# Projections, norms and self outputs in single pieces between score products, in a fused gated attention block on one core

## What was changed

The hooks that ran a whole stage at one step are replaced by lists of pieces with a step each, counted from the start of instance m - 1 (a negative step lies in the instance ahead of it). Each tile of a projection has a step for TensorE, and a step for the engine that empties it; norms, parts and rests have their own. The counts that TensorE waits for follow the order of emptying. The sum of the rotation and the rest of the keys (X = 1) go from VectorE to GpSimd, and the first parts of a self instance from VectorE to ScalarE. The loads of the third batch's context and of inputs 2 and 3 are issued ahead of the stacks of instance 1, and the fourth context's right behind them. A self output is split into pieces in the same way. Instances 0 and 1 are still projected in one run before the first score product.

```diff
     HOOKS = {}
-    for n in range(NI):
+
+    def hook(n, step, *what):
+        a = n * UNITS + step
+        HOOKS.setdefault((a // UNITS, a // STEPS % NG, a % STEPS), []).append(what)
+
+    CROSS_STEPS = [("stats", 0, -34), ("norm", 1, -20), ("norm", 0, -16), ("tile", 2, -12), ("empty", 2, -12), ("tile", 0, -11),
+        ("empty", 0, -11), ("tile", 3, -10), ("empty", 3, -10), ("tile", 1, -6), ("empty", 1, -6), ("tile", 4, -5),
+        ("empty", 4, -5), ("tile", 5, -5), ("empty", 5, -5), ("tile", 6, -4), ("empty", 6, -4), ("part0", 0, -3),
+        ("part1", 0, 1), ("rest", 0, 1), ("empty", 8, 2), ("tile", 8, 2), ("part2", 0, 2), ("tile", 7, 3),
+        ("empty", 7, 3), ("part0", 1, 3), ("rest", 1, 4), ("tile", 9, 5), ("empty", 9, 5), ("part1", 1, 7),
+        ("part2", 1, 10)]
+    SELF_STEPS = [("stats", 0, -28), ("norm", 0, -21), ("norm", 1, -20), ("tile", 0, -14), ("empty", 0, -14), ("tile", 1, -9),
+        ("empty", 1, -8), ("tile", 4, -4), ("empty", 2, -3), ("empty", 4, -3), ("tile", 2, -3), ("tile", 3, -2),
+        ("empty", 3, -2), ("tile", 5, -1), ("empty", 5, 0), ("sum", 0, 1), ("tile", 6, 2), ("empty", 6, 2),
+        ("sum", 1, 2), ("tile", 7, 5), ("empty", 7, 5), ("part0", 0, 5), ("rest", 0, 5), ("tile", 8, 7),
+        ("empty", 8, 7), ("rest", 1, 8), ("part2", 1, 8), ("part0", 1, 10), ("part1", 0, 14), ("part2", 0, 14),
+        ("part1", 1, 16)]
+    FA_STEPS = [("fatile", 0, 12), ("faempty", 0, 12), ("faempty", 1, 15), ("fatile", 1, 15), ("faempty", 2, 19), ("fatile", 2, 19),
+        ("fatile", 3, 23), ("faempty", 3, 23), ("fastats", 0, 32), ("nf", 0, 43)]
+
+    SELF_NO = {m: sum(k_ == "s" for k_, _ in INST[:m + 1]) for m in range(NI)}
+    for n in range(1, NI):
         m = n + 1
-        if 2 <= m < NI:
-            HOOKS.setdefault((n, 0, 11), []).append(("stats", m))
-            HOOKS.setdefault((n, 1, 3), []).append(("norm0", m))
-            HOOKS.setdefault((n, 1, 5), []).append(("norm1", m))
-            HOOKS.setdefault((n, 1, 7), []).append(("proj", m))
-            HOOKS.setdefault((n, 1, 9), []).append(("second", m))
-        if n and INST[n - 1][0] == "s":
-            HOOKS.setdefault((n, 0, 13), []).append(("fa", INST[n - 1][1]))
-            HOOKS.setdefault((n, 1, 12), []).append(("nf", INST[n - 1][1]))
+        if m < NI:
+            for what, i, step in (CROSS_STEPS if INST[m][0] == "c" else SELF_STEPS):
+                hook(n, step, what, m, i)
+        if INST[n - 1][0] == "s":
+            for what, i, step in FA_STEPS:
+                hook(n, step, what, INST[n - 1][1], i)
...
         if s_ == AT_MAX and u_ // STEPS + 1 < GROUPS:
             SLOTS.append(("turned", u_ // STEPS + 1))
-        for stage_, m_ in HOOKS.get((n_, g_, s_), []):
-            if stage_ in ("proj", "fa"):
-                take_stage(stage_, m_)
+        for what_, m_, i_ in HOOKS.get((n_, g_, s_), []):
+            if what_ in ("tile", "fatile"):
+                SLOTS.append(("proj" if what_ == "tile" else "fa", m_, i_))
     SLOT = {key: k for k, key in enumerate(SLOTS)}
 
     FILLED, EMPTIED, done = {}, {}, {"A": 0, "V": 0}
+    EMPTYING = [key for key in SLOTS if key[0] == "proj" and key[1] < 2]
+    for a_ in range(NI * UNITS):
+        EMPTYING.extend(("proj" if what_ == "empty" else "fa", m_, i_)
+                        for what_, m_, i_ in HOOKS.get((a_ // UNITS, a_ // STEPS % NG, a_ % STEPS), [])
+                        if what_ in ("empty", "faempty"))
     for key in SLOTS:
         if key[0] in ("proj", "fa"):
-            who = OWNER[kind_of(key[0], key[1])][key[2]]
-            done[who] += 1
             FILLED[key] = len(FILLED) + 1
-            EMPTIED[key] = (who, done[who])
+    for key in EMPTYING:
+        who = OWNER[kind_of(key[0], key[1])][key[2]]
+        done[who] += 1
+        EMPTIED[key] = (who, done[who])
+    assert set(FILLED) == set(EMPTIED)
...
             stack(0)
-            stack(1)
             next_ctx(2)
             load_x(2)
             load_x(3)
+            stack(1)
+            next_ctx(3)
...
+            def rotated_sum(m, X):
+                pool.wait_ge(s_rot[X], SELF_NO[m])
+                link(pool.tensor_tensor(qk[X][:], qk[X][:], rb[X], ALU.add))
+                pool.sem_inc(s_sum[X], 1)
+
+            def rest(m, X):
+                pool.wait_ge(s_p0[X], m + 1)
+                link(pool.tensor_tensor(qk[X][:], qk[X][:], parts[X][:, 0], ALU.subtract))
+                pool.sem_inc(s_r0[X], 1)
+
+            def third_part(m, X):
+                pool.wait_ge(s_p1[X], m + 1)
+                link(pool.tensor_tensor(parts[X][:, 2], qk[X][:], parts[X][:, 1], ALU.subtract))
+                pool.sem_inc(s_spl[X], 1)
...
-                        for stage, m in HOOKS.get((n, g, s), []):
-                            if stage == "stats":
+                        for what, m, i in HOOKS.get((n, g, s), []):
+                            if what == "stats":
                                 stats(m)
-                            elif stage == "proj":
-                                split(m)
-                            elif stage == "fa":
+                            elif what == "sum":
+                                rotated_sum(m, i)
+                            elif what == "rest":
+                                rest(m, i)
+                            elif what == "part2":
+                                third_part(m, i)
+                            elif what == "fastats":
                                 row_scale(m, "y")
...
-            def first_part(m, X, key):
-                act.wait_ge(s_ta, EMPTIED[key][1])
+            def first_part(m, X):
+                if INST[m][0] == "c":
+                    act.wait_ge(s_ta, EMPTIED["proj", m, 5 + 2 * X][1])
+                else:
+                    act.wait_ge(s_sum[X], SELF_NO[m])
                 ge(act, s_scr[X], m * SCR[X])
                 nc.scalar.activation(parts[X][:, 0], qk[X][:], ACT.Copy).then_inc(s_p0[X], 1)
...
                             max_turned(gi + 1)
                         if s == AT_ROWS and gi + 1 < GROUPS:
                             max_rows(gi + 1)
-                        for stage, m in HOOKS.get((n, g, s), []):
-                            if stage == "norm0":
-                                normalise(m, 0)
-                            elif stage == "norm1":
-                                normalise(m, 1)
-                            elif stage == "proj":
-                                project(m)
-                            elif stage == "second":
-                                second_part(m, 1)
-                            elif stage == "fa":
-                                turned_attention(m)
+                        for what, m, i in HOOKS.get((n, g, s), []):
+                            if what == "norm":
+                                normalise(m, i)
+                            elif what == "empty" and OWNER[INST[m][0]][i] == "A":
+                                (cross_tile if INST[m][0] == "c" else self_tile)(m, i)
+                            elif what == "part0":
+                                first_part(m, i)
+                            elif what == "part1":
+                                second_part(m, i)
+                            elif what == "faempty" and OWNER["fa"][i] == "A":
+                                turned_attention(m, i)
             copy_values(GROUPS - 1)
 
...
-            def rotate(m, X):
-                ge(dve, s_spl[X], m)
-                t = 2 + 3 * X
-                e = full(("proj", m, t))
-                mark(V.tensor_tensor(qk[X][:, 0, :], e, rope_sb[:, 0, :], ALU.mult))
-                V.tensor_tensor(qk[X][:, 1, :], e, rope_sb[:, 1, :], ALU.mult).then_inc(s_tv, 1)
-                o = full(("proj", m, t + 1))
-                mark(V.scalar_tensor_tensor(out=rb[X][:, 0, :], in0=o, scalar=-1.0, in1=rope_sb[:, 1, :],
-                                            op0=ALU.mult, op1=ALU.mult))
-                V.tensor_tensor(rb[X][:, 1, :], o, rope_sb[:, 0, :], ALU.mult).then_inc(s_tv, 1)
-                settle()
-                dve.wait_ge(s_tv, EMPTIED["proj", m, t + 1][1])
+            def cross_values(m, h):
+                if h == 0:
+                    ge(dve, s_pv, (m - 1) * KTS)
+                v = full(("proj", m, 8 + h)).rearrange("p (t h d) -> p t h d", t=2, h=NH)
+                for t in range(2):
+                    ins = V.tensor_tensor(vp[m % 2][:, 2 * h + t, :, 0:DH], v[:, t],
+                                          bv_bc[:].rearrange("p (h d) -> p h d", h=NH), ALU.add)
+                    if t:
+                        ins.then_inc(s_tv, 1)
+                    else:
+                        mark(ins)
+                if h:
+                    dve.wait_ge(s_tv, EMPTIED["proj", m, 9][1])
+                    ready(s_vp)
+
+            def rotate(m, X, half):
+                t = 2 + 3 * X + half
+                if half == 0:
+                    ge(dve, s_spl[X], m)
```

(123 more changed lines are left out.)

## The computation

```python
# x, ctx: [4, 512, 256], 16 heads of 16; the same for each of the 4 batches
def xattn(query, key, value):                      # cross attention
    q = split(query @ wq.T + bq); k = split(key @ wk.T + bk); v = split(value @ wv.T + bv)
    return join(softmax(q @ k^T / sqrt(16)) @ v)
def ffn(src):
    q = split(src @ Wq); k = split(src @ Wk_c @ Wk); v = split(src @ Wv_c @ Wv)
    q = rope(q); k = rope(k)                       # x1*cos - x2*sin, x1*sin + x2*cos
    sa = join(softmax(q @ k^T / sqrt(16)) @ v) @ Wo
    y = rmsnorm(src + sa, norm1_w)
    # then a shared SwiGLU net and a routed one (top 2 of 8 experts), added to y
    return rmsnorm(y + shared(y) + routed(y), norm2_w)
x = x + tanh(g_xattn) * xattn(layernorm(x), ctx, ctx)
x = x + tanh(g_ffn) * ffn(layernorm(x))
```

## The kernel as it stood

| | before |
|---|---|
| median of 3 runs | 829.59 us |
| the profiled execution | 824.33 us |
| its span | 822.6 us |
| TensorE (PE) busy | 749.8 us, 91% |
| VectorE (DVE) busy | 535.7 us, 65% |
| ScalarE (ACT) busy | 415.6 us, 51% |
| GpSimd (POOL) busy | 191.1 us, 23% |
| granted TensorE clock, mean | 0.975 |

### Profiler output for the unedited kernel

How to read it: one execution, slowest core, us unless ns; L and a number is a source line. 1 busy time by engine, 2 the same in 40 slices (tenths; PEclk the granted TensorE clock), 3 DMA queues, 4 the chain that set the end, 5 groups by cost and what they waited for, 6 DMA issues and landing times.

```text
span 822.6 us, 10575 instructions
## 1 busy us (share of the span) xinstructions
PE 749.8 (91%) x3606; PEld 344.0 (42%) x3606; DVE 535.7 (65%) x797; ACT 415.6 (51%) x760; POOL 191.1 (23%) x326
## 2 busy tenths in 40 slices
PE   2978999999999799799889879998999999999994
PEld 2522334234333233234322423422654666448883
DVE  3477884885887887887798788791438312532664
ACT  2626778777775677476567647677211122222000
POOL 2440112303302312301220230010101741400564
PEclk9978999999999999899999999999999999999998
DMA  6492241550540631341153034102300572100011
GB/s 199 141 233 76 60 135 40 154 153 31 165 129 1 186 77 35 118 114 39 39 155 78 1 116 116 40 1 91 116 0 14 204 276 68 61 0 2 26 39 39
DMA packets 51318, 73.33 MB, mean 89 GB/s; under 512 B 6977, under 2 KB 42305, under 8 KB 51265
## 3 DMA queue, kind: packets, MB, share of 16 engines
q1 hardware_dynamic: 47936, 63.93, 27.6%
q0 software_dynamic: 2816, 8.46, 2.7%
q10 hardware_dynamic: 512, 0.26, 0.1%
HBM read 45.04 MB, written 27.33 MB: 88 GB/s over the span
## 4 chain that ended last, share of the span: by engine, by line
PE 65%; DVE 14%; ACT 5%; DMA 5%; POOL 4%; issue 3%; SPq 2%; ACTq 0%; DVEq 0%; POOLq 0%
PE ps L1356 30%; PE ps L1474 11%; PE ps L1494 11%; PE ps L1446 9%; DVE negm L1027 5%; PE ps L1351 2%; DMA w<-scrk 2%; POOL scrf L667 2%; DVE qk L952 2%; ACT hS L811 2%; ACT rows L738 1%; DVE bst L931 1%; PE ps L1462 1%; DMA scrk<-mix 1%; PE ps L1454 1%
## 5 line engine op out<-in xcount | busy, mean ns | idle before, releaser
L1027 DVE TENSOR_REDUCE negm<-ps 128x2 f32<-128x1024 f32 x256 | 301.8, 1222 | 48.4 <-PE ps L1446 43.3
L811 ACT ACTIVATE hS<-ps 128x512 f32<-128x512 f32 x512 | 274.7, 599 | 102.8 <-PE ps L1494 101.1
L1446 PE MATMUL ps<-w 96*128 96x512 bf16 x512 | 159.3, 394 | 19.4 <-DVE hS L1046 11.3
L1494 PE MATMUL ps<-w 98*128 98x512 bf16 x512 | 163.8, 391 | 6.5 <-ACT hS L811 3.0
L1474 PE MATMUL ps<-hS,mix 128*17 128x512 f32 x1024 | 137.8, 610 | 0.2
L1494 PEld LDWEIGHTS ps<-w 98*128 98x128 bf16 x512 | 40.5, 98 | 161.7 <-ACT hS L811 83.4
L1446 PEld LDWEIGHTS ps<-w 96*128 96x128 bf16 x512 | 48.4, 100 | 78.8 <-DVE negm L1027 16.7
L1212 DVE SCALAR_TENSOR_TENSOR ctxs<-qk,ps 128x512 f32<-128x512 f32 x32 | 22.0, 688 | 73.0 <-ACT qk L845 72.5
L845 ACT ACTIVATE qk<-ps 128x512 f32<-128x512 f32 x32 | 19.1, 597 | 82.5 <-PE ps L1356 78.6
L1356 PE MATMUL ps<-w,hS 128*128 x256 | 55.7, 380 | 2.0 <-issue 2.0
L1356 PEld LDWEIGHTS ps<-w,hS 128*128 128x128 f32 x256 | 48.6, 190 | 9.3 <-issue 2.8
(11 more groups left out here) (206 smaller groups left out, 866.5 us busy)
## 6 DMA issues: line engine op xcount, KB each, us to landing
w<-scrq SPq DMA_DIRECT2D x32, 384.0 KB, 4.1
scrq<-mix SPq DMA_DIRECT2D x16, 384.0 KB, 3.3
scrk<-mix SPq DMA_DIRECT2D x24, 256.0 KB, 2.2
scrq<-mix SPq DMA_DIRECT2D x24, 256.0 KB, 2.7
w<-scrk SPq DMA_DIRECT2D x32, 192.0 KB, 4.5
w<-scrk SPq DMA_DIRECT2D x32, 128.0 KB, 4.4
w<-in_L_ffn_W_experts_dram SPq DMA_DIRECT2D x8, 512.0 KB, 8.1
mix<-scrf SPq DMA_DIRECT2D x4, 528.0 KB, 6.6
```

The source lines that it names most:

```text
L811: nc.scalar.activation(prob[:, kt % PROB_SLOTS, s % HG, :], slot_bank(("unit", u)), ACT.Exp, scale=SC).then_inc(s_exp, 1)
L1027: V.tensor_reduce(negm[:, gi % 2, 2 * t2:2 * t2 + 2, h], ps[:, bank:bank + 2, :], AX.X, ALU.max, negate=True).then_inc(s_re, 1)
L1446: last = MM(ps[:, bank + t, :], qs[0:STK, g, h, tt * P:(tt + 1) * P], ks[0:STK, g, h, :], start=True, stop=True)
L1494: MM(take(("unit", u)), ks[:, g, h, kt * P:(kt + 1) * P], qs[:, g, h, :], start=True, stop=True).then_inc(s_sT, 1)
```

## On the chip

Change in run time: -2.5%.

The changed kernel takes 808.62 us (806.7 to 809.7, 4 runs) against 829.07 us of the kernel before in the same job: ratio 0.9748, 95% interval 0.9718 to 0.9778, or 20.5 us less. The profiled execution has a span of 804.8 us against 822.6.

The account below looks back on a forecast made before the run. The prediction took TensorE to set the pace where the change acts: 829.6 less 22 us of idle time, less 5 for the clock, plus 3 of new waits, gives 806 us, 8 times in 10 between 794 and 823.

Parts of the forecast that it names:

- That TensorE sets the pace and that its idle time is what can be won: Attention work, 80 to 570 us: TensorE is busy 458.38 of 490 us at clock 0.98, with 31.6 us idle.
- Two thirds of the idle time back, 22 us, less 3 us of new waits, so 19 net: Attention work: about two thirds of TensorE's 31.6 us idle comes back, 22 us, against 3 us of new small waits.
- That all six projections and the outputs gain: Six spread projections and three outputs, some 70 tiles: tiles go between score products, which TensorE does while a copy runs.
- That an earlier start helps by earlier stacks: Projections: the parts start some 20 steps earlier, so the stacks are loaded sooner; no size of its own given.
- That 6.8 us less of VectorE's work in each self projection helps: Each self projection: two sums, two first parts and the rest, 2 x 1.23 + 2 x 0.69 + 2.92 = 6.8 us, leave VectorE.
- VectorE's own cost of the rest of the keys: End of a self projection on VectorE: the rest is counted at 2.92 us within the 6.8 us.
- 5 us back from the clock: Attention work: the lower clock costs some 10 us (0.02 of 490), and half of that, 5 us, comes back.
- The way to the other side: Some 70 tiles: misplaced pieces stall in-order engines, 0.6 us each, giving about 840 us; chance of slower 0.10.

## Review

### Why the prediction was right

The forecast was 806 us (794 to 823), and 808.6 us was measured.

**Main cause.** The kernel became faster because TensorE's waits at the four self projections went away. Between the first and the last score product of the kernel before, these four waits stand at every self projection (total in us, times, longest):

```profile
PE ps L1446 <- DVE hS L1046: 11.3, 4, 2.9
PE ps L1356 <- ACT nT L770: 3.5, 4, 0.9
PE ps L1407 <- ACT cT L772: 3.1, 4, 0.8
...
PE ps L1411 <- DVE qk L984: 2.4, 4, 0.6
```

The first is for a place in the ring of the maxima, behind VectorE's late head outputs; the next two are for ScalarE's copies of tiles just made, and the last is for VectorE's rotation. Of these 20.3 us, 1.9 are left in the kernel after, so that 18.4 of the 19.6 us of idle time that it saves are theirs. Two moves did this together, each with about half if the steps are counted first: tiles between score products, and the sums, first parts and rest of the keys taken off VectorE. With the new steps alone the kernel took 817.2 us (ratio to the kernel before 0.9863), with the moved work alone 842.9 us (1.0193), with both 808.6 us (0.9748). With both, but only the self projections put back into one run, it took 819.6 us (0.9923); with only the cross projections put back 809.1 us (0.9783), with only the outputs put back 809.3 us (0.9777). The 819.6 us overstate what the run costs: of the 14.8 us that this kernel's loop (first to last score product) is longer, 5.9 come from a place where GpSimd's work, as arranged there, holds up VectorE.

**That TensorE sets the pace and that its idle time is what can be won: right.** Between the first and the last score product its idle time fell from 31.6 to 12.0 us while its busy time stayed (472.8 and 473.1), and the loop became 19.4 us shorter.

**Two thirds of the idle time back, 22 us, less 3 us of new waits, so 19 net: the size was right, in part by luck.** It was 19.6 us. The forecast spread it over six projections and the outputs, and it came almost whole from the four self projections.

**That all six projections and the outputs gain: this step failed.** The two cross projections gained nothing by the starts of the score products: of the eight attention instances, the first three take 175.2 us before and 176.6 after, without the head of the first self projection that now lies in them. In their run of ten tiles before, TensorE never waited for a copy; the waits of 0.9, 0.8, 0.6 and 2.8 us each come four times, at the self projections alone. The three outputs gave some 2 us of the loop.

**That an earlier start helps by earlier stacks: open.** With the early start, the early loads, the outputs in pieces and the work moved off VectorE, but each projection's tiles in one run, the kernel took 820.0 us, 1.1% faster than the kernel before (0.3 to 1.9%). The early start was not tried by itself.

**That 6.8 us less of VectorE's work in each self projection helps: only with the steps.** Each in its own kernel:

| steps | work on VectorE | work on GpSimd and ScalarE |
|---|---|---|
| as before, one run | 504.1 us | 518.1 us |
| as changed, pieces | 495.4 us | 484.7 us |

(the loop from the first to the last score product; by the times of whole executions the ratios to the kernel before are 1, 1.0193, 0.9863 and 0.9748). In a run the move costs 14 us: a sum takes GpSimd 2.35 us where VectorE takes 1.23, five GpSimd operations of 2.12 to 2.35 us stand in a row for 11.6 us, and ScalarE waits for them between its exponentials, so that TensorE waits 12.1 us for exponentials. Spread over some 15 steps, GpSimd has time for them and VectorE is back at the maxima, and the same move brings 10.7 us. The prediction counted the relief of VectorE as a plain gain. It also took 2.92 us for VectorE's own cost of the rest of the keys: that subtraction takes 1.23 us, and the other 1.69 were GpSimd holding it up (below). They stood right ahead of the largest wait, so that by an estimate (4 times 1.69) 6.8 of its 11.3 us go back to this collision; whether moving the rest of the keys alone would have removed it was not tried. The Trainium skill, page "GPSIMD Engine Reference", section 3.1, puts a tensor_tensor addition of 2048 elements on GpSimd at 1.96 times VectorE's time; this case's rows, of 1024 elements, agree, with 2.35 to 1.23 us, 1.91 times.

**5 us back from the clock: paid back elsewhere.** This is the main reason why the sum, about 24 us, is larger than the 20.5 measured. Before, TensorE ran at 1.2 GHz, half of full speed, in a short stretch behind each self projection. The first line is the window that holds nearly all of the longest, with a mean clock of 0.52 (us, busy time of PE PEld DVE ACT POOL, PEclk, DMA share, GB/s); in the timeline, one step's value products took 1.91 us there and 1.05 once the full clock was back:

```profile
342.00:348.60 6.60, 6.00 (x18) 1.32 (x18) 4.09 (x5) 3.73 (x7) 2.13 (x1) 0.52 0.37 123
```
```profile
343.56 1.91 PE L1474 MATMUL ps<-hS,mix 128*17 128x512 f32 x8
...
348.70 1.05 PE L1474 MATMUL ps<-hS,mix 128*17 128x512 f32 x8
```

Behind the start-up, the four stretches before come to 17.0 us, with TensorE busy for 16.0 of them, and the loop after has none: up to 8 us could come back. Yet TensorE's busy time did not fall. The larger part of what took its place is in the rows. In the run of tiles, the products of the keys (L1407) and of the first half of the values (L1411) of a self projection, which use 64 rows each, ran at the same time; their starts are 0.02 us apart:

```profile
406.08 0.66 PE L1407 MATMUL ps<-cT,fkv 64*128 64x512 f32 x1 [0.78 <-ACT cT L772]
406.10 0.70 PE L1411 MATMUL ps<-fkv,cT 64*128 64x256 f32 x2
...
407.01 1.02 PE L1407 MATMUL ps<-cT,fkv 64*128 64x512 f32 x2
408.63 1.13 PE L1411 MATMUL ps<-fkv,cT 64*128 64x256 f32 x4 [0.59 <-DVE qk L984]
```

After, each stands alone between score products:

```profile
309.49 1.12 PE L1482 MATMUL ps<-cT,fkv 64*128 64x512 f32 x2
...
316.16 1.13 PE L1487 MATMUL ps<-fkv,cT 64*128 64x256 f32 x4
```

Counted from start to start and without waits, the products of keys and values of one projection took 3.1 us before and take 4.2 after, 4.6 us more over the four self projections. The rest, some 3 us, is not settled. The clock gate as the cause of the low stretches fits: each stands behind a self projection, in whose run TensorE had waited, and none stands behind a cross projection. The Trainium skill, page "TensorE: Matmul & The Clock Gate", Part 1, has it the same way, that the clock is low by default and that activity of the engine releases it; no run here moved the clock by itself. Not every run with waits was followed by a low stretch: with all projections in one run again and the copies waited for as before, one of the four self projections was.

**The way to the other side.** The prediction's way to some 840 us, misplaced pieces that stall the in-order engines, did not come with this list of steps (12 us of idle time are left), but the same moves at the old steps gave 842.9 us, so the danger was real.

### What to carry to other kernels

Read per stage, not per kernel, which wait a long run of tiles leaves on the engine that sets the pace. Here the runs in which TensorE waited for copies of tiles just made, and behind which VectorE was late, were worth splitting (4.9 and 6.0 us in the two instances that hold one and nothing else). The runs without such waits were not, and splitting has a price of its own where neighbours in the run had shared the array. Moving elementwise work to a slower idle engine pays only where its results are wanted several steps later; move and spread together, and time both alone, since the two can have opposite signs (here +14 us and -10.7 us for one and the same move). Programs in order turn any dependent piece set too early into a wait of everything behind it.

### What the runs showed of the hardware

A GpSimd operation on 128x1024 elements in SBUF held up VectorE operations on SBUF until its end. In the kernel before, VectorE's rest of the keys took 2.92 us instead of 1.23, once at each self projection. One ran from 411.97 to 414.89 us; GpSimd's row in the same timeline:

```profile
411.65 2.15 POOL L592 TENSOR_TENSOR mix<-qk,mix 128x1024 bf16<-128x1024 f32 x1 [2.40 <-ACT mix L753]
```

GpSimd's operation ends at 413.80, and VectorE's ends 1.09 us later, about as if it had begun only then. In the kernel with its tiles in one run a subtraction of 16 elements took 1.98 us instead of 0.17, to the end of a GpSimd operation, and six waits of this kind in front of the turned maxima cost TensorE 8.7 us. In the kernel after, a cast of 16 elements takes 1.61 us at each self projection, again to the end of a GpSimd operation, but TensorE has tiles to do meanwhile and does not wait there. The Trainium skill, page "SBUF — State Buffer", section "Who interferes with whom", says that a VectorE instruction with two SBUF inputs contends with a GpSimd instruction that reads SBUF, over a port pair that is an exclusive lock; both subtractions have two such inputs and agree. VectorE's reduction of the maxima, which reads PSUM, had the same mean of 1.22 us in both kernels.

Not every GpSimd operation did so: beside one of 1.04 us on 128x4 elements, in the kernel with its tiles in one run, the same subtraction kept its 0.17 us.

Two matmuls on 64 rows each, of different halves of the partitions, ran at once when they were issued back to back (starts at 406.08 and 406.10 us), and one after the other when other products stood between them.
